# Person and company row sums by TensorE in 64-column halves, and person loads in transfers of 16 chunks

**Profiler page.** One profiled execution on the slowest core, in us unless ns is written; L12 is line 12 of the kernel. 1 busy time (PEld: TensorE's weight loads), 2 busy tenths in 40 slices (PEclk: granted clock), 3 DMA queues, 4 the chain that ended last, 5 costly groups with the idle time before them and its releaser, 6 DMA issues.

```text
span 133.0 us, 2798 instructions
## 1 busy us (share of the span) xinstructions
PE 111.5 (84%) x1210; PEld 60.9 (46%) x1210; DVE 89.4 (67%) x71; ACT 89.0 (67%) x97; POOL 4.6 (3%) x18
## 2 busy tenths in 40 slices
PE   0089999999987796976968869999999799699990
PEld 0054645666644343443444435554545446355660
DVE  0117191999959457494584845849988999998662
ACT  3185191957759567595685946859568598797660
POOL 7600000000000000000000000000000000000000
PEclk9999856999999999999999999999999999999997
DMA  3999999999999999999999999999999999999912
GB/s 116 414 443 416 421 437 438 438 427 416 410 432 443 438 426 410 427 421 437 427 432 427 421 418 438 418 421 432 421 432 432 413 432 412 414 406 399 350 51 79
DMA packets 5371, 52.83 MB, mean 397 GB/s; under 512 B 608, under 2 KB 1248, under 8 KB 2544
## 3 DMA queue, kind: packets, MB, share of 16 engines
q1 hardware_dynamic: 5216, 52.53, 94.1%
q10 hardware_dynamic: 144, 0.13, 0.3%
HBM read 52.01 MB, written 0.66 MB: 396 GB/s over the span
## 4 chain that ended last, share of the span: by engine, by line
DMA 51%; PE 42%; ACT 3%; DVE 1%; issue 0%; ACTq 0%
DMA ring<-x_piece 47%; PE emb_ps_person L337 18%; PE emb_ps_movie L337 12%; DMA head<-x_piece 4%; PE emb_ps_company L337 4%; ACT floats L272 3%; PE narrow_ps_person L357 3%; PE narrow_ps_movie L357 3%; PE decade_ps L349 1%; PE decade_ps L365 1%; PE category_ps L337 1%; PE narrow_ps_company L357 1%; DVE result_decade L328 0%; PE decade_ps L438 0%; DVE inverse L292 0%
## 5 line engine op out<-in xcount | busy, mean ns | idle before, releaser
L272 ACT CAST floats<-ring 128x1024 f32<-128x1024 int32 (+1 forms) x86 | 81.6, 1013 | 32.9 <-DMA ring<-x_piece 27.7
L315 DVE TENSOR_TENSOR running_person<-running_person,ring 128x1536 f32<-128x1536 f32 x23 | 40.4, 1758 | 22.1 <-DMA ring<-x_piece 20.8
L337 PE MATMUL emb_ps_person<-floats,ring 128*64 128x256 f32 x368 | 44.2, 389 | 8.3 <-ACT floats L272 8.3
L337 PEld LDWEIGHTS emb_ps_person<-floats,ring 128*64 128x64 f32 x368 | 23.2, 136 | 26.9 <-ACT floats L272 18.4
L337 PE MATMUL emb_ps_movie<-floats,ring 128*64 128x256 f32 x232 | 28.8, 389 | 2.5 <-ACT floats L272 2.5
L315 DVE TENSOR_TENSOR running_movie<-running_movie,ring 128x1536 f32<-128x1536 f32 (+2 forms) x15 | 23.7, 1581 | 2.3 <-DMA ring<-x_piece 0.6
L337 PEld LDWEIGHTS emb_ps_movie<-floats,ring 128*64 128x64 f32 x232 | 14.5, 136 | 13.8 <-ACT floats L272 7.7
L337 PE MATMUL emb_ps_person<-floats,head 128*64 128x256 f32 x20 | 4.8, 643 | 7.2 <-ACT floats L272 7.2
L315 DVE TENSOR_TENSOR running_company<-running_company,ring 128x1536 f32<-128x1536 f32 x4 | 7.0, 1759 | 3.8 <-DMA ring<-x_piece 3.6
L357 PE MATMUL narrow_ps_person<-floats,ones 128*32 128x128 f32 (+1 forms) x200 | 8.6, 285 | 0.0
L337 PE MATMUL emb_ps_company<-floats,ring 128*64 128x256 f32 x64 | 8.0, 390 | 0.4 <-ACT floats L272 0.3
(11 more groups left out here) (69 smaller groups left out, 42.0 us busy)
## 6 DMA issues: line engine op xcount, KB each, us to landing
ring<-x_piece SPq DMA_DIRECT2D x17, 2304.0 KB, 21.8
ring<-x_piece SPq DMA_DIRECT2D x2, 1728.0 KB, 19.6
head<-x_piece SPq DMA_DIRECT2D x2, 1152.0 KB, 6.9
ring<-x_piece SPq DMA_DIRECT2D x3, 576.0 KB, 15.4
ring<-x_piece SPq DMA_DIRECT2D x5, 288.0 KB, 14.9
ring<-x_piece SPq DMA_DIRECT2D x1, 1152.0 KB, 16.2
ring<-x_piece SPq DMA_DIRECT2D x1, 864.0 KB, 17.9
mixed<-x_mixed SPq DMA_DIRECT2D x1, 640.0 KB, 6.6
```

What stands on the lines that cost most here:

```text
L272: nc.scalar.copy(unit_floats(u)[:, 0:n * BATCH], indices(i, c, n)).then_inc(converted, 1)
L315: nc.vector.tensor_tensor(total, total, indices(i, c, n), ALU.add).then_inc(summed, 1)
L337: last = nc.tensor.matmul(ps[h * FACTORS:(h + 1) * FACTORS, :], w, idx[:, h * HALF:(h + 1) * HALF], start=start, stop=stop)
```

**Old kernel.**

| | before |
|---|---|
| time, median of 3 runs | 134.84 us (134.78 to 135.16) |
| time of the profiled execution | 134.83 us |
| its span in the profile | 133.0 us |
| TensorE busy | 111.5 us, 84% of the span |
| VectorE busy | 89.4 us, 67% |
| ScalarE busy | 89.0 us, 67% |
| DMA | 52.83 MB, mean 397 GB/s |
| chain of work that ended last | DMA 51%, PE 42%, ACT 3%, DVE 1% |

**Task.**

```python
def _norm_rows(emb, s):
    mask = s != 0
    safe = jnp.where(mask, s, jnp.ones_like(s))
    return jnp.where(mask[:, None], emb / safe[:, None], emb)

decades = _norm_rows(d @ W_dec, jnp.sum(d, axis=1))
movies = m @ W_mov
decades = _norm_rows(decades, jnp.sum(m, axis=1))
categories = _norm_rows(c @ W_cat, jnp.sum(c, axis=1))
persons = _norm_rows(p @ W_per, jnp.sum(p, axis=1))
companies = _norm_rows(q @ W_com, jnp.sum(q, axis=1))
return jnp.concatenate([decades, movies, categories, persons, companies], axis=1)
```

**Change tried.** Person and company sums are now made in the layout of the products, by two halves of 64 columns of ones by 256 batch columns, each in a bank of its own; the narrow form, its copy and its last matmul are kept for movie alone. The widening step and its waits are gone. The ring has six slots instead of five, in one dimension, and the two head tiles of four chunks are now in its sixth slot. One person piece of eight chunks stays; the ten others become five pieces of sixteen chunks that take two slots each. Scaling of person and company comes two additions earlier in VectorE's order.

```diff
-SLOTS = 5
+SLOTS = 6
...
+    @property
+    def slots(self):
+        return range(self.slot, self.slot + -(-self.n // SLOT_CHUNKS))
...
-HEAD = [Piece(run_of(("person", 4)), (3, -1), "head_0"), Piece(run_of(("person", 1), ("company", 3)), (1, 3), "head_1")]
-RING = [[(run_of(("person", 8)), EIGHT)] for _ in range(11)]
+SEQUENCE = [[(run_of(("person", 16)), 2 * EIGHT)] for _ in range(5)]
...
+PIECES = [Piece(run_of(("person", 4)), (3, -1), 5), Piece(run_of(("person", 1), ("company", 3)), (1, 3), 5, 4 * CHUNK),
+          Piece(run_of(("person", 8)), EIGHT, 4)]
...
-FINISH_AFTER = {"category": 6, "person": adds_until("person") + 5, "company": adds_until("company") + 5}
+FINISH_AFTER = {"category": 6, "person": adds_until("person") + 3, "company": adds_until("company") + 3}
...
-        narrow_ps = {name: psum(f"narrow_ps_{name}", P) for name in BIG}
+        sum_ps = {name: psum(f"sum_ps_{name}", HALF) for name in ("person", "company")}
+        narrow_ps = psum("narrow_ps", P)
...
-                before = BEFORE_SLOT.get(i, -1)
-                if before >= 0:
-                    emptied = max(k for k, p in enumerate(PIECES) if p.home == "ring" and p.slot == before)
+                before = [k for k in range(i) if any(slot - SLOTS in PIECES[k].slots for slot in PIECES[i].slots)]
+                if before:
+                    emptied = max(before)
                     sp.wait_ge(products, UNITS_TO[emptied])
                     sp.wait_ge(summed, ADDS_TO[emptied])
...
+            def add_rows(name, column, idx, stop=False):
+                start = ("rows", name) not in opened
+                opened.add(("rows", name))
+                return multiply(sum_ps[name], column, idx, start=start, stop=stop)
...
             def sum_rows(name):
-
                 pe.wait_ge(summed, adds_until(name))
                 for b in range(BLOCKS):
-                    last = sum_narrow(name, ones, block_of(name, b), stop=(b == BLOCKS - 1))
-                last.then_inc(narrow_summed[name], 1)
-
-            def widen(name, before):
-
-                pe.wait_ge(packed_copied[name], 1)
-                pe.wait_ge(finished[before], 1)
-                for j in range(QUARTERS):
-                    h, k = divmod(j, 2)
-                    last = nc.tensor.matmul(sum_ps[name][h * FACTORS:(h + 1) * FACTORS, k * P:(k + 1) * P],
-                                            quarter_rows[:, j, :], packed[name][:], start=(k == 0), stop=(k == 1),
-                                            skip_group_check=True)
+                    last = add_rows(name, ones[:], block_of(name, b), stop=(b == BLOCKS - 1))
                 last.then_inc(row_sums, 1)
...
+                            elif name == "movie":
+                                last = sum_narrow(ones, rows)
                             else:
-                                last = sum_narrow(name, ones, rows)
+                                last = add_rows(name, ones[:], rows)
```

More of the change, by code:

```diff
@@ L46 @@
     split: tuple
-    home: str
-    slot: int = 0
+    slot: int
     at: int = 0
@@ L65 @@
 FOURS = (3, -1, 3, -1)
-HEAD = [Piece(run_of(("person", 4)), (3, -1), "head_0"), Piece(run_of(("person", 1), ("company", 3)), (1, 3), "head_1")]
-RING = [[(run_of(("person", 8)), EIGHT)] for _ in range(11)]
[L68 to L73, removed]
-N_LATE = 6
[L77 to L85, removed]
+SEQUENCE = [[(run_of(("person", 16)), 2 * EIGHT)] for _ in range(5)]
+SEQUENCE += [[(run_of(("person", 4), ("company", 4)), FOURS)], [(run_of(("company", 8)), EIGHT)],
+             [(run_of(("company", 4), ("movie", 4)), FOURS)]]
+SEQUENCE += [[(run_of(("movie", 8)), EIGHT)] for _ in range(3)]
+SEQUENCE += [[(run_of(("movie", sum(map(abs, split)))), split) for split in slot]
+             for slot in (((3, 3),), ((3, 1, -2),), ((3, -1), (3,)), ((1, -1), (2,), (1, -1), (1,)),
+                          ((1,), (1,), (1,), (1,)))]
+PIECES = [Piece(run_of(("person", 4)), (3, -1), 5), Piece(run_of(("person", 1), ("company", 3)), (1, 3), 5, 4 * CHUNK),
+          Piece(run_of(("person", 8)), EIGHT, 4)]
+_slot = SLOTS
+for _pieces in SEQUENCE:
+    _at = 0
+    for _chunks, _split in _pieces:
+        PIECES.append(Piece(_chunks, _split, _slot, _at))
+        _at += len(_chunks) * CHUNK
+    _slot += -(-_at // (SLOT_CHUNKS * CHUNK))
+N_LATE = 6
 assert {n: sum(p.chunks.count(n) for p in PIECES) for n in BIG} == WHOLE
@@ L134 @@
 SUM_AFTER = {"person": piece_units("person"), "company": piece_units("company"), "movie": UNITS_TO[LATE_FROM - 1]}
-PACK_BEFORE = {"person": SUM_AFTER["person"] + 2, "company": SUM_AFTER["company"] + 2, "movie": FIRST_UNIT[LATE_FROM + 1]}
-CONVERT_AFTER = {"person": SUM_AFTER["person"] + 4, "company": SUM_AFTER["company"] + 4, "movie": UNITS_TO[LATE_FROM + 2]}
-FINISH_AFTER = {"category": 6, "person": adds_until("person") + 5, "company": adds_until("company") + 5}
+PACK_BEFORE = FIRST_UNIT[LATE_FROM + 1]
+CONVERT_AFTER = UNITS_TO[LATE_FROM + 2]
+FINISH_AFTER = {"category": 6, "person": adds_until("person") + 3, "company": adds_until("company") + 3}
 def build(nc, x_pieces, x_mixed, x_short, out):
@@ L149, in sem @@
             return ctx.enter_context(nc.semaphore(name))
-        ring = sb("ring", [P, SLOTS, SLOT_CHUNKS * CHUNK], I32)
-        heads = [sb(f"head_{i}", [P, p.words], I32) for i, p in enumerate(HEAD)]
+        ring = sb("ring", [P, SLOTS * SLOT_CHUNKS * CHUNK], I32)
         mixed = sb("mixed", [P, 2 * BATCH + 4 * FACTORS], I32)
@@ L158, in build @@
         ones = sb("ones", [P, FACTORS])
-        quarter_rows = sb("quarter_rows", [P, QUARTERS, FACTORS])
-        packed = {name: sb(f"packed_{name}", [P, P]) for name in BIG}
+        quarter_rows = sb("quarter_rows", [P, QUARTERS])
+        packed = sb("packed", [P, P])
         decade_rows = sb("decade_rows", [P, 1])
@@ L169, in build @@
         emb_ps = {name: psum(f"emb_ps_{name}", HALF) for name in BIG}
-        narrow_ps = {name: psum(f"narrow_ps_{name}", P) for name in BIG}
+        sum_ps = {name: psum(f"sum_ps_{name}", HALF) for name in ("person", "company")}
+        narrow_ps = psum("narrow_ps", P)
         category_ps = psum("category_ps", 2 * HALF)
         emb_ps["category"] = category_ps[:, 0:HALF]
-        sum_ps = {name: category_ps[:, HALF:2 * HALF] for name in ("category", "person", "company")}
+        sum_ps["category"] = category_ps[:, HALF:2 * HALF]
         decade_ps = psum("decade_ps", QUARTERS * (FACTORS + 2))
@@ L186, in build @@
         summed = sem("summed")
-        narrow_summed = {name: sem(f"narrow_summed_{name}") for name in BIG}
-        packed_copied = {name: sem(f"packed_copied_{name}") for name in BIG}
+        narrow_summed = sem("narrow_summed")
+        packed_copied = sem("packed_copied")
         row_sums = sem("row_sums")
@@ L198, in tile_of @@
             p = PIECES[i]
-            if p.home == "ring":
-                return ring[:, p.slot % SLOTS, p.at:p.at + p.words]
-            return heads[i][:]
+            at = p.slot % SLOTS * SLOT_CHUNKS * CHUNK + p.at
+            return ring[:, at:at + p.words]
         def indices(i, c, n):
@@ L247, in _ @@
                 pool.wait_ge(masks_set, 6 + j)
-                nc.gpsimd.memset(quarter_rows[j * NARROW:j * NARROW + 1, j, :], 1.0).then_inc(masks_set, 1)
+                nc.gpsimd.memset(quarter_rows[j * NARROW:j * NARROW + 1, j:j + 1], 1.0).then_inc(masks_set, 1)
             pool.wait_ge(masks_set, 10)
@@ L256, in _ @@
             for u, (i, c, n) in enumerate(UNITS):
[L257 to L260, removed]
+                if u == PACK_BEFORE:
+                    act.wait_ge(narrow_summed, 1)
+                    nc.scalar.copy(packed[:], narrow_ps).then_inc(packed_copied, 1)
                 if u >= FLOAT_UNITS:
@@ L351, in sum_by_quarter, with sum_narrow @@
                 return last
-            def sum_narrow(name, rows, idx, stop=False):
-                start = ("narrow", name) not in opened
-                opened.add(("narrow", name))
+            def add_rows(name, column, idx, stop=False):
+                start = ("rows", name) not in opened
+                opened.add(("rows", name))
+                return multiply(sum_ps[name], column, idx, start=start, stop=stop)
+            def sum_narrow(rows, idx, start=False, stop=False):
                 for j in range(QUARTERS):
-                    last = nc.tensor.matmul(narrow_ps[name][j * NARROW:(j + 1) * NARROW, :], rows[:, 0:NARROW],
+                    last = nc.tensor.matmul(narrow_ps[j * NARROW:(j + 1) * NARROW, :], rows[:, 0:NARROW],
                                             idx[:, j * P:(j + 1) * P], start=start, stop=stop)
@@ L362, in multiply_a @@
                 embed("person", mixed_weights(0)[0:A_DECADE, :], idx[0:A_DECADE, :])
-                sum_narrow("person", ones[0:A_DECADE, :], idx[0:A_DECADE, :])
+                add_rows("person", ones[0:A_DECADE, :], idx[0:A_DECADE, :])
                 for j in range(QUARTERS):
@@ L374, in multiply_b @@
```

(22 more changed lines are left out.)

**Predicted.** Loads were taken to bound most of the span and TensorE the end from 114.98 us. 134.84 + 1.7 of TensorE lateness - 0.4 from longer transfers = 136.1 us, range 135.2 to 136.9 us.

**After the run.** Change in run time: -0.45%.

The change made the kernel faster: 134.42 us (median of 5 runs, 134.35 to 134.43) against 135.00 us for the kernel before (5 runs, 134.78 to 135.16). The ratio is 0.9955, with a 95% interval of 0.994 to 0.997, so 0.45% faster where 1% slower was forecast. The profiled executions took 134.43 and 134.83 us, with spans of 132.6 and 133.0 us.

What follows compares the result with a forecast made beforehand.

Steps and rivals of the forecast that it cites:

- the loads set the pace, and TensorE the last 15 us: Whole span: DMA loads bound most of it, at 427 GB/s from 60 to 80 us; TensorE runs gapless from 114.98 us.
- fewer, longer transfers gain 0.4 us: Person loads, 54 us: half the advantage of the best stretch's 435 GB/s gives 0.5 us, taken as 0.4 us gained.
- TensorE would be late by 1.7 us: TensorE from 73.71 us: 43.0 us of work, so it reaches the late stage at 116.7 us instead of 114.98.
- the sums can only cost: Person and company sums on TensorE: direct ones rise from 0.32 to 0.48 us a chunk, running blocks from 0.84 to 1.4.
- The way to the other side: TensorE: wide sums cost no more than narrow, 2.6 us less work, end follows loads at 134.4 us; chance of faster 0.09.

**Why the prediction was wrong.**

**The cause of the outcome.** The kernel became faster, not slower, since the loads end sooner and the work added to TensorE stays inside its waiting. The transfers of 16 chunks put alone into the kernel before gave 0.25% (134.56 us against 134.99), the new sums alone 0.23% (134.71 us); together that is near the 0.45% measured (134.42 us against 135.00). Why the sums gain their half is not settled. With the whole change the last person chunks landed at 72.18 us instead of 72.61, and TensorE, behind from 73 to 106 us, still waited 1.04 us before the late stage that sets the end.

**That the loads set the pace, and TensorE the last 15 us: right.** With 24 more matmuls in the changed kernel TensorE lost its wait before the late stage, that stage's later groups started 0.5 us later, and so did the last one; the time rose by 0.58 us.

**That fewer, longer transfers gain 0.4 us: right, and shown by a run.** Alone they gained about 0.34 us. The size was half of what one stretch at 435 GB/s promised, a guess, and its coming out so near is partly luck. Halving the person transfers instead (22 of 4 chunks for 11 of 8) cost 0.8 us, with the late stage 0.97 us later. Rows of 36,864 bytes took 1,368 ns, 10 ns less than two of 18,432 bytes. The Trainium skill, DMA: Bandwidth & Descriptors, section "Why small descriptors are slow (HBM only)", has a small fixed cost for each packet and each descriptor. The trace agrees in that a row of twice the length takes less than twice the time (1,368 ns against 2 x 689).

**That TensorE would be late by 1.7 us: wrong, and this turned the sign.** The prediction summed TensorE's work from the last person transfer to the late stage as 43.0 us, with 0.48 us a chunk for a product and as much for a wide sum. Measured are 113.60 - 73.28 = 40.3 us. The 0.48 was 3.85/8 from a group that begins right behind a wait for ScalarE. There ScalarE converts two chunks in about 0.95 us, four such conversions taking 3.89 us, and TensorE follows them: the waits lie inside the group and count as busy. Running behind, TensorE takes 81.35 - 77.90 = 3.45 us for eight chunks, 0.43 us each, and a wide sum takes (82.21 - 81.35)/2 = 0.43 us as well. From start to start the seventy products took 31.5 us where 33.7 were forecast, the nine person and company sums 3.9 instead of 4.3, and the two running blocks 2.65 instead of 2.9: together nearly 3 us less.

The true price stood in the trace of before, in TensorE's timeline of the stretch in which it was behind at the start:

```profile
26.85 3.67 PE L337 MATMUL emb_ps_person<-floats,ring 128*64 128x256 f32 x32
30.46 0.65 PE L357 MATMUL narrow_ps_person<-floats,ones 128*32 128x128 f32 x16
31.03 3.67 PE L337 MATMUL emb_ps_person<-floats,ring 128*64 128x256 f32 x32
```

Eight chunks take 30.46 - 26.85 = 3.61 us there, and with their narrow sums 31.03 - 26.85 = 4.18 us. At 3.61/8 = 0.45 us a product and a wide sum, the same addition gives, as an estimate, 31.6 + 4.1 + 2.1 + 2.7 = 40.5 us, so 114.2 us and no lateness at 114.98. With wide sums eight chunks take 82.21 - 77.90 = 4.31 us: the wide form costs 0.13 us for eight chunks, where 0.3 us was forecast. A group with no idle bracket, behind another such group, is the one to price from.

**That the sums can only cost: wrong.** Put alone they gained 0.23% (0.13 to 0.32%), about 0.3 us. Why is not settled. The program itself comes in over the DMA engines, in nine packets before and in eight with the new sums. One packet less is at most a part of the gain: padding the changed kernel to nine packets with 80 matmuls of one column left it at 134.40 us, and cutting the kernel before to eight, by leaving out sums of 20 person chunks, gave 134.79 us against 134.87, not clear of noise. From the start of the late stage to its last group three traces with eight packets take 14.19 us and four with nine 14.19 to 14.39, the kernel before 14.26. The Trainium skill, Runtime: NRT & Kernel Launch, section "Instruction fetch mechanics", says that programs come in blocks of 16 KiB and that crossing into the next is mostly hidden; the traces agree, with eight or nine packets of 16,384 bytes of about 1.1 us, of which the ninth cost from nothing to 0.2 us by these traces. The gap between the trace of the sums alone and that of the kernel before is only 0.04 us (the profiled executions took 134.79 us, in a range of 134.54 to 134.80, and 134.83 us, in a range of 134.70 to 135.31), so the rows don't show where the rest is gained. Whether it is the missing widening, the wide form or the scaling that comes two additions sooner was not tried.

**The way to the other side.** The prediction named 134.4 us for a TensorE that catches up before 114 us. That is what happened, and the time; but it caught up since products were cheaper than priced, and not because wide sums cost the same as narrow ones. The time agrees in part by luck: it gave the whole gain to the loads, which alone came to 134.56 us, and had none from the sums.

**What to carry to other kernels.**

Price an engine's work from a stretch in which it runs behind, without idle brackets; a group that starts right after a wait holds the pace of the engine that feeds it. Before work is added to an engine beside a stream of loads, count its slack as the idle time shown plus that hidden pacing: here 1.9 us where the brackets showed 1.2. Where the loads set the end, longer rows in fewer transfers are worth a few tenths of a microsecond, as long as the engine that must take the larger piece at once can catch up before the end.

**What the runs showed of the hardware that was not expected.**

One transfer of 16 chunks near the start made TensorE wait 6.26 us. From 29 to 34 us, right behind that wait, the granted clock was 0.50 of full speed, the 1.2 GHz level; from 35 us on it was 1.00, the 2.4 GHz level, with TensorE busy in between. Two windows (columns as in the section on the result) and the timeline of TensorE after:

```profile
29.00:34.00 5.00, 4.38 (x22) 2.48 (x24) 4.76 (x9) 5.00 (x6) 0.00 (x0) 0.50 1.01 435
35.00:40.00 5.00, 5.00 (x50) 3.24 (x48) 4.69 (x4) 1.76 (x3) 0.00 (x0) 1.00 0.96 413
```

```profile
29.62 5.85 PE L338 MATMUL emb_ps_person<-floats,ring 128*64 128x256 f32 x32 [6.26 <-ACT floats L273]
...
36.16 3.62 PE L338 MATMUL emb_ps_person<-floats,ring 128*64 128x256 f32 x32
```

The group took 2.2 us longer than the later one (1.9 us longer than the 3.92 us of a group right behind a wait at the higher level), and the time did not feel it: TensorE was waiting for loads again (1.81 us) before 51.45 us.

The ninth instruction packet is visible at the end of the loads. In the traces with nine, the DMA rate from 118 us on ends in a stretch of about 1.2 us at 19 to 25 GB/s; one sixteenth of 427 GB/s is 26.7, so by this one engine is still loading when the others are done. In the changed kernel with eight, that stretch is missing.
